# Graph attention on one core: two rows of each 128-row gather are brought by single-row transfers of SP

### What does this kernel compute?

```python
z = jnp.einsum('ni,hoi->nho', h, Wfc)          # 3750 x 8 x 64, stored as rows of 512 float32
...
alpha = ex / denom[dst]
msg = alpha[:, :, None] * z[src]
out = jax.ops.segment_sum(msg, dst, num_segments=N)
```

### What was edited?

The first 8 groups of a layer are gathered as before. From then on GpSimd gathers 126 rows per list. SP, after it has freed a slot, reads the row numbers of the last two partitions of each list from `src_groups` into a register and starts a transfer of one row of 2 KB for each, four per group. The semaphores that VectorE waits for become one for GpSimd's gathers and one for SP's rows in each slot.

```diff
--- before.py
+++ after.py
@@ -64,6 +64,7 @@
 SCALE_BLOCK = 16
 SCALE_RING = 64
 SLOTS = 8
+SP_ROWS = 2
 LOOK = NT - SLOTS
 RING = LOOK + 5
 WIDE = RING + 7
@@ -1099,7 +1100,8 @@
         if layer == 1:
             shift, total = (k.weights[:, :, n] for n in range(2))
             squares = k.token_slots[:, 0:NT, 1].bitcast(F32)
-        gathered = [[sem(f"gathered{r}_{j}") for j in range(J)] for r in range(SLOTS)]
+        gathered, rows_loaded = ([sem(f"{n}{r}") for r in range(SLOTS)] for n in ("gathered", "rows_loaded"))
+        by_pool = lambda g: P if g < SLOTS else P - SP_ROWS
         lanes = k.banks[:, OPEN + 1, 0:P]
         scales = k.banks[:, 6:8, :].rearrange("p b n -> p (b n)")
         slot = lambda g: (g + 1) % SLOTS
@@ -1169,8 +1171,8 @@
                         pool.wait_ge(slot_free, g - SLOTS + 1)
                     for j in range(J):
                         n = g * J + j
-                        pool.indirect_dma_start(zg[:, r, j, :], None, k.z_rows[:, :],
-                                                bass.IndirectOffsetOnAxis(k.src_groups[:, n:n + 1], 0)).then_inc(gathered[r][j], 16)
+                        pool.indirect_dma_start(zg[0:by_pool(g), r, j, :], None, k.z_rows[:, :],
+                                                bass.IndirectOffsetOnAxis(k.src_groups[0:by_pool(g), n:n + 1], 0)).then_inc(gathered[r], 16)
 
             @block.sync
             def _(sp):
@@ -1179,6 +1181,11 @@
                 for n in range(NGR - SLOTS):
                     sp.wait_ge(summed, sp.value_load(k.group_freed[0:1, n:n + 1], min_val=1, max_val=STEPS))
                     sp.sem_inc(slot_free, 1)
+                    g = n + SLOTS
+                    for j in range(J):
+                        for p in range(P - SP_ROWS, P):
+                            row = sp.value_load(k.src_groups[p:p + 1, g * J + j:g * J + j + 1], min_val=0, max_val=N - 1)
+                            sp.dma_start(zg[p:p + 1, slot(g), j, :], k.z_rows[bass.ds(row, 1), :]).then_inc(rows_loaded[slot(g)], 16)
 
             @block.vector
             def _(dve):
@@ -1212,8 +1219,9 @@
                         dve.wait_ge(scales_ready, g // SCALE_BLOCK + 1)
                     if g % SCALE_BLOCK == SCALE_BLOCK // 2 and g + SCALE_BLOCK // 2 < NGR:
                         load_scales(g // SCALE_BLOCK + 1)
-                    for j in range(J):
-                        dve.wait_ge(gathered[slot(g)][j], (g // SLOTS + 1) * 16)
+                    dve.wait_ge(gathered[slot(g)], (g // SLOTS + 1) * J * 16)
+                    if g >= SLOTS:
+                        dve.wait_ge(rows_loaded[slot(g)], g // SLOTS * J * SP_ROWS * 16)
                     z = zg[:, slot(g), :, :].rearrange("p j (h d) -> p (j h) d", h=H)
                     at = g % SCALE_RING * J * H
                     v.tensor_tensor(z, z, bcast_last(scales[:, at:at + J * H], DH), ALU.mult).then_inc(msg_ready, 1)
```

### What did one profiled run look like?

How to read it: one execution, slowest core, us unless ns; L and a number is a source line. 1 busy time by engine, 2 the same in 40 slices (tenths; PEclk the granted TensorE clock), 3 DMA queues, 4 the chain that set the end, 5 groups by cost and what they waited for, 6 DMA issues and landing times. The chain is left out here.

```text
span 3392.7 us, 37928 instructions
## 1 busy us (share of the span) xinstructions
PE 2887.3 (85%) x9160; PEld 1414.7 (42%) x9161; DVE 1996.7 (59%) x3511; ACT 653.3 (19%) x1092; POOL 1557.9 (46%) x1505
## 2 busy tenths in 40 slices
PE   6999889888987881599999569988988889675998
PEld 4555422222224551355554335533222222274665
DVE  5777876666656766523321436578666666676554
ACT  2001300000005640111111210023111111251333
POOL 4670077777760000244443037302777777402655
PEclk9999999999997875699999779999999999857999
DMA  8475477777761211155564777525777777455776
GB/s 257 112 131 157 132 209 209 209 210 209 210 196 60 75 75 56 46 140 151 143 149 113 167 135 135 129 91 156 211 210 211 210 211 211 146 197 165 125 124 106
DMA packets 345756, 524.73 MB, mean 155 GB/s; under 512 B 174474, under 2 KB 179834, under 8 KB 344966
## 3 DMA queue, kind: packets, MB, share of 16 engines
q0 software_dynamic: 115872, 317.04, 37.2%
q1 hardware_dynamic: 100310, 198.61, 18.4%
q10 hardware_dynamic: 129424, 7.21, 2.6%
HBM read 436.01 MB, written 86.70 MB: 154 GB/s over the span
## 5 line engine op out<-in xcount | busy, mean ns | idle before, releaser
L1172 POOL DMA_INDIRECT zg<-z_rows,src_groups x940 | 892.1, 949 | 476.3 <-issue 275.4
L1251 PE MATMUL bank<-zg,aggregate_onehot 128*128 x1888 | 946.6, 626 | 117.3 <-DVE zg L1219 110.8
L1219 DVE TENSOR_TENSOR zg<-zg,bank 128x1024 f32<-128x1024 f32 x470 | 573.8, 1221 | 424.4 <-DMA zg<-z_rows,src_groups 423.7
L1251 PEld LDWEIGHTS bank<-zg,aggregate_onehot 128*128 128x128 f32 x1888 | 302.6, 188 | 759.7 <-issue 747.1
L1885 POOL DMA_INDIRECT exp_xg<-hn_rows,exp_gather_tok x64 | 71.6, 1119 | 501.6 <-DVE exp_gather_tok L1947 380.1
L780 PE MATMUL bank<-alpha,front_table 128*120 128x512 bf16 x1152 | 283.3, 382 | 14.2 <-issue 12.6
L1154 ACT ACTIVATE acc<-bank 128x512 f32<-128x512 f32 x60 | 35.8, 597 | 1081.0 <-PE bank L1251 1081.0
L438 POOL DMA_INDIRECT front_d<-src_scores,src_chunks x192 | 188.4, 981 | 97.7 <-issue 58.2
L338 PE MATMUL bank<-zg,x 128*128 128x512 f32 x480 | 220.2, 615 | 13.7 <-ACT front_z L347 10.1
L657 DVE SCALAR_TENSOR_TENSOR front_z<-zg,half_tile,bank 120x512 f32<-120x512 bf16 x192 | 143.4, 747 | 150.2 <-PE bank L780 149.6
L780 PEld LDWEIGHTS bank<-alpha,front_table 128*120 128x120 bf16 x1152 | 153.2, 134 | 183.8 <-issue 105.8
(11 more groups left out here) (432 smaller groups left out, 3418.7 us busy)
## 6 DMA issues: line engine op xcount, KB each, us to landing
exp_w<-in_L_ffn_w SPq DMA_DIRECT2D x32, 1024.0 KB, 7.4
zg<-src_key SPq DMA_DIRECT2D x64, 384.0 KB, 3.6
zg<-src_tile SPq DMA_DIRECT2D x64, 384.0 KB, 3.8
zg<-z_rows,src_groups POOLq DMA_INDIRECT x940, 3.7
exp_w<-in_L_ffn_W SPq DMA_DIRECT2D x2, 4096.0 KB, 17.5
x_rows<-x SPq DMA_DIRECT2D x10, 768.0 KB, 3.5
hn_rows<-zg SPq DMA_DIRECT2D x10, 768.0 KB, 3.5
x<-x_rows SPq DMA_DIRECT2D x5, 1536.0 KB, 14.2
```

Source lines behind the costliest of these rows:

```text
L1172: pool.indirect_dma_start(zg[:, r, j, :], None, k.z_rows[:, :], bass.IndirectOffsetOnAxis(k.src_groups[:, n:n + 1], 0)).then_inc(gathered[ ...
L1219: v.tensor_tensor(z, z, bcast_last(scales[:, at:at + J * H], DH), ALU.mult).then_inc(msg_ready, 1)
L1251: mm = nc.tensor.matmul(k.banks[:, bass.ds(bank, 1), :].rearrange("p a n -> p (a n)"), onehot_at(n)[:, j, :], zg[:, bass.ds(at, 1), j, :]. ...
```

### What were the times without the change?

| | us |
|---|---|
| median of 3 runs | 3389.3 (3374.13 to 3394.33) |
| profiled execution, its time | 3394.35 |
| profiled execution, its span | 3392.7 |
| GpSimd busy | 1557.9 (46%) |
| TensorE busy | 2887.3 (85%) |
| VectorE busy | 1996.7 (59%) |
| gathers of the aggregation, GpSimd busy | 892.1, in 940 gathers of 949 ns |

### Did it help?

Slower: a run takes 44.3% more time than it did.

| | before | after |
|---|---|---|
| median, us | 3388.49 (3369.49 to 3397.61, 10 runs) | 4890.33 (4876.33 to 4895.85, 10 runs) |
| ratio to before | 1 | 1.4432 (95% interval 1.4403 to 1.4461) |
| span of the profiled execution, us | 3392.7 | 4890.1 |

What follows compares the result with a forecast made beforehand. The prediction took SP to become the limit at about 4.0 us a group against GpSimd's 2.51: 1.49 us more for each of 454 groups, 676 us, giving 4060 us, with 3800 to 4250 us holding 8 times in 10.

Steps and rivals of the forecast that it cites:

- GpSimd set the pace before: In the steady aggregation GpSimd's gathers were the limit, 2.51 us for a group of two, with TensorE hardly a tenth behind.
- taking two rows off a gather would save at most 13 us: On GpSimd, if time were in proportion to rows: 15 ns a gather, 13 us over the 908 gathers that shrink.
- SP would become the limit: SP's added work outlasts GpSimd's 2.51 us a group and holds back gathers and VectorE: 1.49 us more for 454 groups, 676 us.
- the size of SP's group: On SP, four rows at 0.85 us, 0.433 us for the slot and time between instructions: about 4.0 us a group.
- five register loads (four rows, one slot): In SP's group, each load of a row number or for a slot was taken to cost 0.268 us.
- between instructions: In SP's group, some tens of ns between instructions were to raise 3.84 us to about 4.0 us.
- four transfers with a computed address: In SP's group, each single-row transfer was taken to cost 0.043 + 0.029 + 0.346 = 0.418 us.
- The other side: Loads overlap issues and one-row transfers cost SP far less: SP under 2.5 us a group, kernel near 3376 us.

### Why was the prediction right in its cause and wrong in its size?

The main cause of the 1502 us: SP needs 5.84 us for each group of 256 edges, to free a slot and to bring four single rows, where GpSimd needed 2.51 us to gather the whole group. SP runs without a wait: the gap ahead of the instruction that frees a slot, 1.84 us at the median before, is at most 62 ns in the first aggregation. 454 groups x 3.33 us give 1512 us. With the same four transfers a group but the row numbers fixed at build time, so that SP loads none, the kernel took 3414.44 us, so what costs is SP finding out and issuing each row, not moving it.

- That GpSimd set the pace before, with 2.51 us a group, was right. With GpSimd's part of the change alone (126 rows, merged semaphores) the kernel took 3404.44 us against 3386.12.
- That taking two rows off a gather would save at most 13 us was a bound. It saved nothing: a gather rose from 949 to 975 ns.
- That SP would become the limit, in one loop with the slots that it frees, was right. GpSimd waited 1565 us for SP, and VectorE 1829 us for single rows. Two transfers a group, beside gathers of 126 rows, gave 3.33 us a group and 3737.53 us.
- The step that failed is the size of SP's group: about 4.0 us was forecast and 5.84 measured. By that the forecast was 4060 us and the time 4890.33, outside the range of 3800 to 4250. Three terms make up the miss of 1.84 us (measured: means of the first aggregation):

| term of SP's group | forecast, us | measured, us |
|---|---|---|
| five register loads (four rows, one slot) | 5 x 0.268 = 1.34 | 4 x 0.491 + 0.503 = 2.47 |
| between instructions | 0.16 | 28 x 0.045 = 1.26 |
| four transfers with a computed address | 4 x 0.418 = 1.67 | 4 x 0.319 = 1.28 |

- The register load was mis-sized by 1.13 us a group. 268 ns was read from a loop in which SP had waited ahead of each load and issued nothing. The same load, of `group_freed`, took 488 ns in the changed kernel, and 528 with the four transfers from fixed rows before it and no other load. With the four loads of a group put ahead of its four transfers three of the loads took 283 ns in place of 505, and the kernel 4515.63 us in place of 4890.33. Loads alone, without transfers, took 283 ns behind a load of the same list and 436 to 447 behind one of the other list, and the kernel 3689.8 us. So a transfer just ahead makes a load dear, and so does a change of list; why they do is not shown.
- The time between instructions was mis-sized by 1.10 us a group. "Some tens of ns" was right for one gap, but a group has 28 instructions, and I gave all of them 0.16 us together.
- The transfer was over-sized by 0.39 us a group: one row took SP 248 ns to issue in the first aggregation (264 in the second), where the row that I took, of a 256 KB load, took 346. That softened the miss.
- The other side, in which loads overlap the issues and SP keeps up, did not happen: SP's instructions follow one another, each with its gap.

The Trainium skill, page "DMA: Bandwidth & Descriptors", section "Latency and other measured facts", gives a register load from a tensor a floor of about 600 ns. This case measured less, 268 ns behind a wait and 497 ns behind a transfer; the measurement decides. An estimate by the page's figure would be 5 x 0.6 = 3.0 us a group for the loads, against 2.47 measured. The same page, section "Issuing engines are not separate DMA queues", says that the time a sequencer takes to initiate a DMA is usually small relative to the DMA itself. For a row of 2 KB whose number must be loaded first the trace shows 1.27 us of SP's time, and here that time was the limit.

### What carries over to other kernels?

Cost a sequencer's loop as a stream: count its instructions, add some 45 ns for each besides its duration (the mean gap here), and compare the sum with the pace of the engine that it feeds. A duration read where the sequencer idles need not hold in a busy loop: here the register load rose from 268 to 497 ns. What stands just ahead of an instruction counts, so look for the row in a loop as busy as the one planned. An indirect gather should be shortened only after its time at the new row count is measured.

### What did the runs show that was not expected?

- The gather's time on GpSimd did not follow the rows: 949 ns for 128, 975 for 126, 2541 for 127. With 127 rows a gather became 1030 packets in place of 96, and the median time to landing in the stretch from 700 to 900 us rose from 3.9 to 12.2 us. The rows travelled in 62 packets of 4 KB and one of 2 KB; 936 of the others had 8 bytes, where a gather of 126 rows has 8 such and one of 128 none. Where these come from is not shown by these runs. The Trainium skill, page "DMA: Bandwidth & Descriptors", section "Why a DMA increments its semaphore by 16 and not by 1", says that a transfer is spread over the largest number of DMA engines up to 16 that divides its outer sizes, and names 127 partitions as a case of 1; it adds that on Trainium2 some direct copies issued by GpSimd are spread all the same. Whether this gather was on one engine is not shown: its packets took 27.9 us together (61.0% of 16 engines over 200 us, by 70 gathers) and it landed after 12.2 us at the median, so at least two of them ran at a time, but no run here shows which engines took them.
- SP's register loads were slow while GpSimd ran those gathers of 127 rows, with SP bringing one row of each list: 816 ns at the median for `src_groups`, against 475 in the run with two transfers beside gathers of 126.
- TensorE's clock fell in the changed kernel. In the stretch from 600 to 700 us the mean granted clock was 0.65 of full, between the levels of 1.2 and 2.4 GHz, where it was 1.00 before, and a matmul of line 1259 took 926 ns on average in place of 626. It cost nothing visible: TensorE was still busy for only 60.7 of 100 us, and SP did not wait for it. Idle time alone does not tell when the clock falls: with two transfers a group, at 3.33 us, TensorE was busy for 69.7 us of the same stretch, and its clock was 1.00.
